# A mixture of experts' routing: row scatters by GpSimd replaced by a table of slots built on TensorE, with rows gathered per slot tile

### Which function is being tuned?

```python
xn = (x - mu) * rsqrt(var + EPS) * ln_gamma + ln_beta
abel_out = gelu(xn @ abel_w + abel_b)                 # dense branch
logits = xn @ moe_gate_w + moe_gate_b                 # 8 experts
topw, topi = top_k(logits, 2);  topw = softmax(topw)
h  = gelu(einsum('bsd,edh->ebsh', xn, ew1) + eb1)     # 256 -> 512
eo = einsum('ebsh,ehd->ebsd', h, ew2) + eb2           # 512 -> 256
moe_out = sum over the two chosen experts of topw * eo, then three rotations expm(gens[i])
gate = sigmoid(concat(abel_out, moe_out) @ gc_w + gc_b)
y = x + abel_out * (1 - gate) + moe_out * gate
```

### What does the change do?

No row is scattered before the experts. ScalarE makes the normalised rows instead of VectorE, into a ring of four groups, and SyncE stores them in token order in DRAM (`normalised`). For every group VectorE and GpSimd write one-hot rows in bf16 (`lanes`, 128 columns on each of the two; `columns`, 256 columns on VectorE), and TensorE adds 16 bf16 products per group into one PSUM bank (`enter`): the table holds, for each slot, the token's place in its tile, its choice and its tile. At the end ScalarE copies the table, four small products select the entries of the 71 slot tiles, VectorE decodes them into the addresses `takes` and `gives`, and GpSimd gathers each slot tile's rows with an indirect DMA. The results are scattered by `gives`, so VectorE's two small operations per tile in `route_back` are gone, as are the zero tiles written behind each expert's rows. The dense branch works in halves in one bank, since the table takes another.

```diff
 # VectorE
-    def normalise(g):
+    def factors(g):
...
-        for t in range(GT):
-            v.tensor_scalar(xh[:, g * GT + t, 0:C], xs[:, g * GT + t, :], nrm.root[q][:, 1, t:t + 1], nb[u][:, 1, t:t + 1], ALU.mult, ALU.add).then_inc(xh_ok, 1)
...
     def locate(g):
...
-        v.tensor_copy(slot[:, :, tiles(g)], posf).then_inc(slot_ok, 1)
+        then(v.tensor_copy(whole_pos, posf.rearrange("p k t -> p (k t)")))
+        v.tensor_scalar(parts[:, 0], whole_pos, P - 1, None, ALU.bitwise_and)
+        then(v.tensor_scalar(parts[:, 1], whole_pos, P.bit_length() - 1, None, ALU.logical_shift_right))
+        after(v, table_ps, g)
+        v.tensor_copy(lane[g % 2], parts).then_inc(slot_ok, 1)
+    def hot(g):
+        u = g % 2
+        v.wait_ge(slot_ok, g + 1)
+        for i in range(2 * GT):
+            v.tensor_scalar(lanes[u][:, i, 0:P], grid[:, 0:P], lane[u][:, 0, i:i + 1], pone[:, i // GT:i // GT + 1], ALU.is_equal, ALU.mult).then_inc(hot_ok, 1)
+            v.tensor_scalar(columns[u][:, i, :], grid[:], lane[u][:, 1, i:i + 1], None, ALU.is_equal).then_inc(hot_ok, 1)
...
+    v.wait_ge(found_ps, 1)
+    v.tensor_scalar(second, found_at[:, 0, :], P + 0.5, None, ALU.is_gt)
+    v.tensor_scalar(empty, found_at[:, 0, :], 0.5, None, ALU.is_lt)
+    then(v.tensor_copy(target, found_at[:, 0, :]))
+    then(v.scalar_tensor_tensor(source, found_at[:, 1, :], float(P), target, ALU.mult, ALU.add))
+    then(v.scalar_tensor_tensor(source, second, float(-P), source, ALU.mult, ALU.add))
+    v.tensor_scalar(takes, source, -1.0, 0.0, ALU.add, ALU.max).then_inc(found_ok, 1)
...
 # GpSimd
-        for t in range(h * GT, (h + 1) * GT):
-            for k in range(2):
-                pool.indirect_dma_start(out=xg, out_offset=bass.IndirectOffsetOnAxis(ap=slot[:, k, t:t + 1], axis=0), in_=xh[:, t, :], in_offset=None).then_inc(scat, 16)
-    pool.wait_ge(texp_ok, 2)
-    pool.wait_ge(padded, 16 * E)
-    pool.wait_ge(scat, 16 * 2 * NT)
+        for i in range(2 * GT):
+            pool.tensor_scalar(lanes[h % 2][:, i, P:], grid[:, 0:P], lane[h % 2][:, 0, i:i + 1], float(h * GT + i % GT), ALU.is_equal, ALU.mult).then_inc(tile_ok, 1)
+    for k in range(4):
+        pool.wait_ge(spilled[k], BACK)
+    pool.wait_ge(found_ok, 1)
     def fetch(j):
-        at = pool.value_load(trow[0:1, j:j + 1], min_val=0, max_val=E * REGION)
-        pool.dma_start(xr[j % RING], xg[bass.ds(at, P), :]).then_inc(x_ld[j % RING], 16)
+        pool.indirect_dma_start(out=xr[j % RING], out_offset=None, in_=xn, in_offset=bass.IndirectOffsetOnAxis(ap=takes[:, j:j + 1], axis=0)).then_inc(x_ld[j % RING], 16)
...
 # ScalarE
+    def normalise(g):
...
+        for t in range(GT):
+            act.activation(xhat[g % XRING][:, t, :], xs[:, g * GT + t, :], ACT.Identity, scale=nrm.root[q][:, 1, t:t + 1], bias=nb[u][:, 1, t:t + 1]).then_inc(xh_ok, 1)
...
+    act.wait_ge(table_ps, NG + 1)
+    copy(act, tableT.rearrange("p c q -> p (c q)"), table).then_inc(tableT_ok, 1)
 # TensorE
+    def enter(g):
+        u = g % 2
+        pe.wait_ge(hot_ok, 4 * GT * (g + 1) + 1)
+        pe.wait_ge(tile_ok, 2 * GT * (g + 1))
+        for i in range(2 * GT):
+            for c in range(2):
+                last = pe.matmul(table[:, c * 2 * P:(c + 1) * 2 * P], columns[u][:, i, c * P:(c + 1) * P], lanes[u][:, i, :], start=False, stop=(g == NG - 1 and i == 2 * GT - 1), skip_group_check=True)
+        last.then_inc(table_ps, 1)
...
         if g < NG:
             turn(g)
...
         if g >= 2:
-            dense(g - 1)
+            enter(g - 2)
+        if g >= 2:
+            dense(g - 1, 0)
         if g < NG:
             route(g)
         if g >= 2:
             rank(g - 1)
...
+        if g >= 1:
+            dense(g - 1, 1)
...
+    enter(NG - 1)
...
+    for q in range(2):
+        for c in range(2):
+            last = pe.matmul(found_at[:, q, :], tableT[:, c, q * P:(q + 1) * P], chosen[:, c, 0:SLOTS], start=(c == 0), stop=(c == 1))
+    last.then_inc(found_ps, 1)
```

More of the change, by code:

```diff
@@ L40, in build @@
     SLOTS = 2 * T // P + E - 1
-    REGION = T + P
+    REGION = NT * P
+    XRING = 4
     CW = C + 2
     WORK = 7168
-    ROUTE = 669
+    ROUTE = 597
     QROW = 32
@@ L107, in build @@
         sidx = sb("sidx", [P, SLOTS])
-        zero = sb("zero", [P, CW])
-        token = sb("token", [P, NT])
+        grid = sb("grid", [P, E * NT], BF16)
+        pone = sb("pone", [P, 2])
+        dump = sb("dump", [P, SLOTS + 1])
         ctxm = sb("ctxm", [HD + 1, B, C])
@@ L213, in weights @@
             ei, bi = a2.take(E, dt=I32), a2.take(E, dt=I32)
-            ti, ri, zi = a2.take(NT, dt=I32), a2.take(NT, dt=I32), a2.take(1, dt=I32)
+            ti, gi = a2.take(NT, dt=I32), a2.take(E * NT, dt=I32)
+            oi, di = a2.take(2, dt=I32), a2.take(SLOTS + 1, dt=I32)
             ji = a2.take(SLOTS, dt=I32)
+            assert (SLOTS + 1) % DUMPS == 0
             w_small, w_ew, w_gens, w_proj = sem("w_small"), sem("w_ew"), sem("w_gens"), sem("w_proj")
-            zero_ok, zeroed = sem("zero_ok"), sem("blank_tile")
             consts, iotas, order = sem("consts"), sem("iotas"), sem("pool_order")
@@ L275, in _ @@
                                      ).then_inc(w_ew, 16)
-                    sp.wait_ge(zero_ok, 2)
-                    sp.dma_start(xg[E * REGION:E * REGION + P, :], zero[:]).then_inc(zeroed, 16)
-                    sp.wait_ge(zeroed, 16)
+                    sp.wait_ge(w_small, 16 * 14)
+                    sp.wait_ge(w_ew, 16 * (KC + HC))
                 @block.gpsimd
@@ L298, in _ @@
                     pool.iota(ti, pattern=[[P, NT]], base=0, channel_multiplier=0).then_inc(iotas, 1)
-                    pool.iota(ri, pattern=[[2 * P, NT]], base=0, channel_multiplier=2).then_inc(iotas, 1)
-                    pool.iota(zi, pattern=[[0, 1]], base=2 * T + 2 * P * (DUMPS - 1), channel_multiplier=2).then_inc(iotas, 1)
+                    pool.iota(gi, pattern=[[1, E * NT]], base=0, channel_multiplier=0).then_inc(iotas, 1)
+                    pool.iota(oi, pattern=[[P, 2]], base=1, channel_multiplier=1).then_inc(iotas, 1)
+                    pool.iota(di, pattern=[[0, (SLOTS + 1) // DUMPS], [2 * P, DUMPS]], base=2 * T + 2, channel_multiplier=2
+                              ).then_inc(iotas, 1)
                     pool.iota(ji, pattern=[[1, SLOTS]], base=0, channel_multiplier=0).then_inc(iotas, 1)
@@ L354, in _ @@
                     v.tensor_copy(steps[:], ti)
-                    v.tensor_copy(token[:], ri)
+                    v.tensor_copy(grid[:], gi)
+                    v.tensor_copy(pone[:], oi)
+                    v.tensor_copy(dump[:], di)
                     then(v.tensor_copy(sidx[:], ji))
@@ L615, in build @@
         dtop, wts = route.take(NT), route.take(NT, 2)
[L616 to L620, removed]
+        texp = route.take(SLOTS, dt=I32)
+        takes, gives = route.take(SLOTS, dt=I32), route.take(SLOTS, dt=I32)
         def context():
@@ L867, in mixture @@
             eq, cand = mine[:, 0], mine[:, 1]
+            whole_pos = a.take(2 * GT, dt=I32)
+            parts = a.take(2, 2 * GT, dt=I32)
+            lane = [a.take(2, 2 * GT) for _ in range(2)]
             cnt = [a.take(GT, E, dt=BF16) for _ in range(2)]
@@ L874, in mixture @@
             done = rt.take(E, dt=I32)
-            ntile, tincl, ends = rt.take(E), rt.take(E), rt.take(E)
+            ntile, tincl = rt.take(E), rt.take(E)
+            tableT = rt.take(2, 2 * P, dt=BF16)
+            chosen = rt.take(2, SLOTS + 1, dt=BF16)
             cmpn, cmpt, weight = rt.take(E, NT), rt.take(SLOTS, E - 1), rt.take(SLOTS, E - 1)
-            tf, row, used = rt.take(SLOTS), rt.take(SLOTS), rt.take(SLOTS)
+            texpf, row, used = rt.take(SLOTS), rt.take(SLOTS), rt.take(SLOTS)
+            second, empty, source, target = (rt.take(SLOTS) for _ in range(4))
             z, gate, shut = ([rt.take(GT) for _ in range(2)] for _ in range(3))
@@ L882, in mixture @@
             x.take(2 * 2 * (KC + HC) * P)
-            xr = [x.take(CW) for _ in range(RING)]
+            xr = [x.take(C) for _ in range(RING)]
             xrT = [rows[:, u, :, 0:KC * P] for u in range(2)]
@@ L888, in mixture @@
             junk = x.take(C)
-            back = [x.take(1, dt=I32) for _ in range(RING)]
-            spot = [x.take(1) for _ in range(RING)]
             assert RING == DUMPS
+            xa = Arena(flat(xh))
+            xhat = [xa.take(GT, C) for _ in range(XRING)]
+            lanes = [xa.take(2 * GT, 2 * P, dt=BF16) for _ in range(2)]
+            columns = [xa.take(2 * GT, E * NT, dt=BF16) for _ in range(2)]
+            assert E * NT == 2 * P
             cb = Arena(flat(xh))
@@ L898, in mixture @@
             xT_ps, xT_ok, ab_ps, gelu_ok, lg_ok = s("xT_ps"), s("xT"), s("dense_ps"), s("gelu"), s("logits")
-            dve, cnt_ok, rank_ps, pos_ok, slot_ok, rows_ok = (s("order"), s("cnt"), s("rank_ps"), s("pos"), s("slot"), s("rows"))
```

(154 more changed lines are left out.)

32 lines of the change are left out of this document (4 added, 28 removed).

### Where does the old version spend its time?

How to read it: one execution, slowest core, us unless ns; L and a number is a source line. 1 busy time by engine, 2 the same in 40 slices (tenths; PEclk the granted TensorE clock), 3 DMA queues, 4 the chain that set the end, 5 groups by cost and what they waited for, 6 DMA issues and landing times. The chain is left out here.

```text
span 1410.5 us, 25901 instructions
## 1 busy us (share of the span) xinstructions
PE 1137.2 (81%) x7112; PEld 988.3 (70%) x7113; DVE 876.6 (62%) x2780; ACT 497.6 (35%) x953; POOL 413.0 (29%) x478
## 2 busy tenths in 40 slices
PE   6796896982699999953799989997970999999930
PEld 5663674872589888952689878896860888888920
DVE  6536764887366666636776667545774566666648
ACT  1011562342244444421333333332431434444435
POOL 3001110477344444420000000001676334444410
PEclk9898997697799999986899999998885999999975
DMA  9400242258543333333011101000466753433347
GB/s 287 150 0 0 98 162 100 77 207 267 179 151 90 105 90 90 89 101 137 0 46 46 46 5 42 1 0 1 167 232 208 240 189 106 134 105 102 105 173 239
DMA packets 75432, 161.11 MB, mean 114 GB/s; under 512 B 11270, under 2 KB 36562, under 8 KB 75354
## 3 DMA queue, kind: packets, MB, share of 16 engines
q1 hardware_dynamic: 54794, 104.93, 21.8%
q0 software_dynamic: 19776, 54.45, 12.9%
q10 hardware_dynamic: 784, 0.79, 0.2%
HBM read 88.66 MB, written 71.47 MB: 114 GB/s over the span
## 5 line engine op out<-in xcount | busy, mean ns | idle before, releaser
L1451 PE MATMUL bank<-ew,rows 128*128 x852 | 300.1, 352 | 4.8 <-DVE rows L1086 3.1
L1452 PE MATMUL bank<-low_in,rows 128*128 x852 | 273.1, 321 | 0.0
L1453 PE MATMUL bank<-ew,rows 128*128 x852 | 272.8, 320 | 0.0
L1238 POOL DMA_INDIRECT results<-xh x142 | 141.6, 997 | 298.2 <-DVE xh L1114 284.3
L1451 PEld LDWEIGHTS bank<-ew,rows 128*128 128x128 f32 x852 | 161.8, 190 | 18.5 <-issue 11.6
L1453 PEld LDWEIGHTS bank<-ew,rows 128*128 128x128 f32 x852 | 161.3, 189 | 11.8
L1452 PEld LDWEIGHTS bank<-low_in,rows 128*128 128x128 f32 x852 | 162.3, 191 | 6.1
L1333 ACT ACTIVATE xh<-bank 128x512 f32<-128x512 f32 x142 | 85.0, 599 | 224.9 <-PE bank L1453 224.9
L606 POOL TENSOR_TENSOR work<-work,mhalf 128x8 f32<-128x8 f32 (+1 forms) x20 | 37.9, 1894 | 404.7 <-DVE work L599 404.7
L1123 DVE TENSOR_TENSOR rows<-bank,rows 128x512 fp32r<-128x512 f32 x142 | 98.2, 692 | 91.9 <-ACT rows L170 74.3
L1219 POOL DMA_INDIRECT slots_in<-xh,work x128 | 127.4, 995 | 49.4 <-issue 36.5
(11 more groups left out here) (317 smaller groups left out, 2031.3 us busy)
## 6 DMA issues: line engine op xcount, KB each, us to landing
xh<-slots_in POOLq DMA_DIRECT2D x142, 129.0 KB, 2.6
low_in<-low SPq DMA_DIRECT2D x32, 512.0 KB
xh<-results SPq DMA_DIRECT2D x14, 1032.0 KB, 5.3
residual<-xs SPq DMA_DIRECT2D x16, 512.0 KB, 6.3
dense<-ab SPq DMA_DIRECT2D x16, 512.0 KB, 6.5
xs<-residual SPq DMA_DIRECT2D x16, 512.0 KB, 4.7
ab<-dense SPq DMA_DIRECT2D x9, 512.0 KB, 6.3
xs<-in_L_attn_a_x_dram SPq DMA_DIRECT2D x4, 1024.0 KB
```

Source lines behind the costliest of these rows:

```text
L1238: pool.indirect_dma_start(out=yg, out_offset=bass.IndirectOffsetOnAxis(ap=back[j % RING], axis=0), in_=yr[j % RING], in_offset=None).then_ ...
L1451: pe.matmul(o, hi, f32r(high(c)), start=(c == 0), stop=False)
L1452: pe.matmul(o, hi, f32r(low(c)), start=False, stop=False)
L1453: last = pe.matmul(o, lo, f32r(high(c)), start=False, stop=(stop and c == chunks[-1]))
```

### How fast was the old version?

| | us |
|---|---|
| median of 3 runs (lowest, highest) | 1411.75 (1410.81, 1412.97) |
| profiled execution: time, span | 1412.15, 1410.5 |
| TensorE matmul busy in the span | 1137.2 |
| VectorE busy | 876.6 |
| ScalarE busy | 497.6 |
| GpSimd busy | 413.0 |
| GpSimd scatters into `slots_in` (L1219), 128 in both mixtures | 127.4 |
| second mixture, 1070 to 1092 us: TensorE matmul busy | 0.18 of 22.00 |
| second mixture, 1130 to 1335 us: TensorE matmul busy | 203.63 of 205.00 |

### What was predicted before the run?

GpSimd's scatters set the experts' start; TensorE bounds the expert stage. Ranks at 1068 plus 4, 6, 2.5 and 3.5 us bring the first tile near 1084, 7 us earlier; twice, 14 us: 1398 us, range 1376 to 1414.

### Did it help?

Slower: a run takes 6.5% more time than it did.

The changed kernel takes 1504.0 us (1501.74 to 1504.7, four runs) against 1412.18 us for the kernel before (four runs): a ratio of 1.0648 (95% interval 1.0631 to 1.0665), 92 us slower. The forecast was 14 us faster.

A forecast was written before the change was run, and what follows sets the result against it.

The forecast's parts named there:

- 33 us behind the last ranks: Second mixture: first slot tile arrives at 1091.7, some 33 us after the ranks, behind GpSimd's last row scatter; TensorE nearly idle.
- 10 us net: Routing of the groups, per mixture: added TensorE and VectorE work, less shrinkage of a 6.00 us wait, puts ranks at 1068.
- that tail (4 + 6 + 2.5 + 3.5): After the ranks, in us: addresses and one-hot rows 4, VectorE's slot arithmetic 6, selection and decoding 2.5, gather issue and landing 3.5.
- the dearer fetch: Expert stage: bound by TensorE, 203.63 busy of 205.00 us, so a fetch costing GpSimd more does not matter.
- 2 us on TensorE: Routing, per group: 16 more bf16 products of 256 columns on TensorE; 16 us per mixture.
- 1 to 1.5 on VectorE: Routing, per group: VectorE's extra us from sixteen one-hot rows less four normalisations, partly beside TensorE's addition.
- 0.14 us pipelined: Routing, VectorE: price of each of sixteen one-hot rows per group, at most 0.22 us, some 0.14 pipelined.
- four normalisations at 0.42: Routing, VectorE: work it loses per group, four normalisations of 0.42 us.
- 0.13 us: Routing, TensorE: price of each added product, about 0.13 us, by the eight that took 1.03 us.
- The rival in the prediction: Routing: one-hot rows, GpSimd's share and products in series every group; ranks 1084, first tile 1100, time 1428 us; slower, chance 0.21.
- the predicted gain: Whole kernel: first slot tile near 1084, 7 us earlier, twice: 14 us; chance of faster 0.70.

### Why was the prediction wrong?

The prediction said that GpSimd's scatters kept the experts waiting for 33 us behind the last ranks, that the change would take them away, and that the routing of the groups would grow by only 10 us net per mixture: 14 us faster in all. The kernel became 92 us slower.

**The cause.** The change puts one-hot rows and table products of one group ahead of the next group's ranks on in-order engines, twice over. On TensorE the table products wait in program order for GpSimd's rows; on ScalarE the copy that feeds the logits stands behind a normalising that waits for VectorE, whose one-hot rows stand ahead of the choice. With both chains a group took 15.0 to 16.9 us behind the first one of a mixture, where groups had followed each other in as little as 6.6 us; with only the first chain left it took the same 15.0 to 16.9, with only the second 14.0 to 17.2 as long as there was a later group to normalise. With the table products moved last on TensorE alone the kernel took 1480.05 us; with the normalising moved behind the copy alone, 1493.86; with both, 1436.76, with the same instructions on every engine. Order therefore accounts for 67 of the 92 us. That includes what the clock gave back: 16 table products, 3.57 us in most groups of the change, took 1.91 to 3.14 with both orders changed.

**What held.** The scatters were the wait at the end: from the last ranks to the first slot tile the time fell from 33 to 19 us in each mixture. The prediction had 16 us for that tail (4 + 6 + 2.5 + 3.5), so it took the wait away 3 us too generously. The expert stage did not mind the dearer fetch: from the second tile of the second mixture to the end it took 314.1 us before and 314.3 after.

**The step that failed** is the sum for the routing, "I take 10 us net". It measured 51.5 and 54.6 us. Even with both orders changed it stays at 19.9 and 19.4 us. The step failed in three ways.

- It added work per engine (2 us on TensorE, 1 to 1.5 on VectorE, partly side by side) and asked whether the engines had room. From first to last ranks of the second mixture TensorE's matmul busy time rose from 55.3 to 79.5 us and VectorE's busy time from 51.0 to 72.0, about 3 us per group on each; the stretch rose from 65.4 to 120.0, so each of them also stood idle for 30 to 34 us more. TensorE's idle time ahead of the table products alone is 80.7 us in the two mixtures. What should have been drawn is the way from one group's ranks to the next's, through the program order of each engine.
- GpSimd's eight rows had no price in the sum. They take 786 ns each on average, 6.6 us per group with the gaps between them. The Trainium skill's GPSIMD Engine Reference, section 4.1 (Engine selection), calls one-input elementwise work there "roughly line-rate"; the runs do not agree for these small tiles, since VectorE, when it wrote the same 128x128 rows, took a median of 255 ns for each, and GpSimd 759. Yet GpSimd's slowness is not the cause by itself: with its rows written by VectorE the kernel still took 1481.93 us.
- VectorE's rows and the table products were priced too low. A row was taken at 0.14 us pipelined, an estimate for which the prediction names no row of the trace; 16 rows took 3.6 us, 0.23 each. With 16 rows at 0.14 to 0.22 us less four normalisations at 0.42, the prices give 0.6 to 1.8 us per group, around the 1 to 1.5 that were taken; VectorE's busy time rose by about 3. A product was taken at 0.13 us, where 16 took 3.57 us, 0.22 each: the products ran at the lower granted clock, 0.50 throughout, after 5.6 us of idling. The Trainium skill's page TensorE: Matmul & The Clock Gate, section "What's actually happening", says that the throttled level is the default and that activity releases it; the trace agrees, with 1.91 us for the same 16 products where TensorE came from work.

**The rival in the prediction had the first chain**, rows and products in series in every group, at 4 us times eight less 6, and 1428 us; it did not have the second chain. Its price was 26 us more routing per mixture, about half of the 51.5 and 54.6 us measured.

**Smaller, and not expected:** the second slot tile comes 4 us later after the first (4.6 to 8.5 us). VectorE's 16 dense gates of the last four groups, some 7.6 us, used to run inside the wait for the scatters; now they stand in its program order ahead of the first tile's second half, and TensorE waits 5.02 us for it. This is read from the trace; it was not tried apart. An estimate from these numbers: with 14 us less behind the ranks and 4 us more behind the first tile, a routing that had grown by just the 10 us would have left nothing of the predicted gain.

**What stays open** is the division of the last 26 us, by which both reorderings together remain above the kernel before, measured with them at 1410.70 us. By the traces the routing is still 39 us longer in the two mixtures, the way from the last ranks to the first slot tile 28 us shorter, and the way on to the second tile 7 us longer; some 5 us lie elsewhere. VectorE is busy some 20 us longer in each routing than before the change, and it carries the chain in part of the groups; in others TensorE's second dense half waits for a GELU behind ScalarE's normalising. With eight reductions more per group, 42 us of extra work on VectorE, the kernel took 1457.76 us, 21 more. How much of the 26 is VectorE's rows, the clock, or ScalarE's order was not separated.

### What carries over to other kernels?

When work is added to a software-pipelined loop, trace the way from one iteration's result to the next one's through every engine's program order, and add up that chain; free room on each engine says little if an instruction that waits stands ahead of one that the next iteration needs. Look for a second chain of nearly the same length before crediting a fix: here moving the table products last on TensorE and the normalising behind the copy on ScalarE gave 24 and 10 us alone and 67 together. A consumer that nobody waits for until the end, as this table, belongs behind the work that feeds the next iteration.

### What did the runs show of the hardware?

A one-input compare and multiply on 128x128 bf16 took GpSimd between 704 and 1170 ns, and VectorE, when it wrote these rows in GpSimd's place, between 245 and 272 ns. Eight such rows followed each other on GpSimd every 0.81 to 0.87 us in the group read above; VectorE took 0.19 us per row in a run of 24, of 128 and 256 columns. An indirect gather of 128 rows of 1,024 bytes kept GpSimd busy for 984 ns on average, as much as the scatter it replaced (995 ns), where the direct fetch of a tile had taken 553.
